# Start addresses of SBUF tiles, two more chunks on two bank pairs, and generator pairs at other chunks

## The diff under test

Two small tiles get more columns, so that the tiles behind them begin at other addresses. `wscale` stands ahead of `w1_hi`, `w1_lo`, `mlp_in`, `mlp_in_hi0`, `mlp_in_lo0`, the softmax tiles and the generator's condition; `row_rstd` stands behind all these and ahead of every other tile. In the first SwiGLU tile, chunks 5 and 6 too alternate between the two bank pairs; the first generator pair, which writes banks 2 and 3, then waits for chunk 5's product. In the looped tiles the generator pairs stand at chunks 2 and 5 of even tiles and 0, 3 and 6 of odd tiles (before: 1, 4, 7 and 2, 5), and in the tile behind the loop at 1, 4 and 7 (before: 0, 3, 6). Their number stays 16.

```diff
-            wscale=sb("wscale", [P, 8]),
+            wscale=sb("wscale", [P, 16]),
...
-        core["rows"] = [sb("row_squares", [P, T // P]), sb("row_rstd", [P, 4])]
+        core["rows"] = [sb("row_squares", [P, T // P]), sb("row_rstd", [P, 12])[:, 0:4]]
...
             if not isinstance(t, int):
-                return {f: (s.turns, (6 if s.slot(1, 2) else 3) + i) for i, f in enumerate((2, 5) if s.slot(1, 2) else (1, 4, 7))}
-            first, chunks = {0: (0, (6,)), 1: (1, (2, 6)), 6: (13, (0, 3, 6)), 7: (16, ())}[t]
+                return {f: (s.turns, (5 if s.slot(1, 2) else 3) + i) for i, f in enumerate((0, 3, 6) if s.slot(1, 2) else (2, 5))}
+            first, chunks = {0: (0, (6,)), 1: (1, (2, 6)), 6: (13, (1, 4, 7)), 7: (16, ())}[t]
...
-            return bank[2 * (f % 2) + i if s.first_tile(1) and f < 5 else i]
+            return bank[2 * (f % 2) + i if s.first_tile(1) and f < 7 else i]
...
-                doubled = s.first_tile(1) and f < 5
+                doubled = s.first_tile(1) and f < 7
...
                     pe.wait_ge(S["factors_ready"], 1)
+                    pe.wait_ge(S["g_done"], 6)
```

## The program it belongs to

```python
# layer 2, x: [64, 64, 256], t: [64, 64]
x = x + a_alpha * _attention(_ada_rmsnorm(x, t, attn_gamma_w, attn_beta_w), W_q, W_k, W_v, W_o)
return x + f_alpha * _swiglu(_ada_rmsnorm(x, t, ffn_gamma_w, ffn_beta_w), gate_w, hidden_w, out_w, out_b)

def _swiglu(x, gate_w, hidden_w, out_w, out_b):
    return jax.nn.silu(x @ gate_w.T) * (x @ hidden_w.T) @ out_w.T + out_b

# layer 3: every sequence has its own adapter weights
dWd = ((h_lang @ Wdd.T + bdd) * DELTA_SCALE).reshape(B, BN, D)
dWu = ((h_lang @ Wdu.T + bdu) * DELTA_SCALE).reshape(B, D, BN)
```

## Where the time went without the edit

| | before |
|---|---|
| median time | 760.51 us (3 runs, 760.49 to 761.48) |
| profiled execution, its own time | 760.3 us |
| its span | 758.4 us |
| PE busy | 738.4 us (97%) |
| PEld / DVE / ACT / POOL busy | 602.6 / 522.7 / 357.5 / 424.0 us |
| L1197 (gate and hidden) in the chain that ended last | 22% |
| L434 (layer 1, up) in the chain | 22% |
| L1227 (SwiGLU output) in the chain | 12% |

### Profiler output for the unedited kernel

The page is one execution under the profiler, slowest core; times in us unless marked ns, Lnnn a source line. Parts: engine busy times, 40 slices in busy tenths (PEclk is TensorE's granted clock), DMA queues, the critical chain, the costliest instruction groups (busy, mean ns, idle before and its releaser), DMA issues.

```text
span 758.4 us, 18754 instructions
## 1 busy us (share of the span) xinstructions
PE 738.4 (97%) x6756; PEld 602.6 (79%) x6756; DVE 522.7 (69%) x769; ACT 357.5 (47%) x693; POOL 424.0 (56%) x417
## 2 busy tenths in 40 slices
PE   8999999999999899999999999999999999999995
PEld 6888888888888799999987777677777776788883
DVE  3877777777789888888884564746465645543567
ACT  4444444444447678888874333323242323223454
POOL 3656656565777988999987414233333233100576
PEclk9999999999999999999999999999999999999998
DMA  8955444444432100000004455686747676696563
GB/s 246 285 106 105 105 111 103 101 107 118 118 77 52 46 3 2 3 0 0 3 3 125 155 175 180 185 263 212 218 167 222 231 220 187 207 333 252 199 220 125
DMA packets 80812, 105.58 MB, mean 139 GB/s; under 512 B 39761, under 2 KB 53297, under 8 KB 80625
## 3 DMA queue, kind: packets, MB, share of 16 engines
q1 hardware_dynamic: 79600, 103.19, 45.7%
q10 hardware_dynamic: 1152, 1.59, 0.8%
HBM read 75.09 MB, written 21.26 MB: 127 GB/s over the span
## 4 chain that ended last, share of the span: by engine, by line
PE 86%; POOL 4%; DVE 3%; issue 2%; DMA 2%; SPq 1%; ACT 1%; DVEq 0%; POOLq 0%; ACTq 0%
PE banks L1197 22%; PE banks L434 22%; PE banks L1227 12%; PE banks L1043 4%; PE banks L1248 4%; PE banks L451 4%; PE banks L1120 3%; PE banks L1078 3%; PE banks L1161 2%; PE banks L1102 2%; PE banks L1136 2%; PE banks L1851 2%; DMA x_sb<-in_x_t 2%; PE banks L1841 2%; PE banks L1830 1%
## 5 line engine op out<-in xcount | busy, mean ns | idle before, releaser
L1578 DVE TENSOR_TENSOR g<-banks,silu 128x512 f32<-128x512 f32 x64 | 44.1, 690 | 85.1 <-PE banks L1197 57.8
L1582 DVE TENSOR_TENSOR g_lo<-g,g_hi 128x512 fp32r<-128x512 f32 x64 | 54.6, 853 | 47.6 <-ACT g_hi L1418 47.6
L1412 ACT ACTIVATE silu<-banks 128x512 f32<-128x512 f32 x64 | 38.2, 596 | 101.5 <-PE banks L1197 101.5
L1418 ACT ACTIVATE g_hi<-g 128x512 fp32r<-128x512 f32 x64 | 40.4, 632 | 96.5 <-DVE g L1578 95.5
L434 PE MATMUL banks<-up_hi,xs_hi 128*128 128x512 f32 x256 | 82.0, 401 | 2.5 <-POOL xs_lo L363 1.3
L1197 PE MATMUL banks<-mlp_in_hi,w_hi 128*128 128x512 f32 x252 | 79.2, 395 | 1.2 <-ACT silu L1412 1.2
L434 PE MATMUL banks<-up_lo,xs_hi 128*128 128x512 f32 x256 | 79.4, 391 | 0.1
L434 PE MATMUL banks<-up_hi,xs_lo 128*128 128x512 f32 x256 | 79.2, 391 | 0.0
L1197 PE MATMUL banks<-mlp_in_lo,w_hi 128*128 128x512 f32 x252 | 78.7, 393 | 0.0
L1197 PE MATMUL banks<-mlp_in_hi,w_lo 128*128 128x512 f32 x252 | 78.6, 393 | 0.0
L658 DVE SCALAR_TENSOR_TENSOR h<-banks,rstd,gelu 128x512 f32<-128x512 f32 x64 | 47.9, 749 | 35.6 <-ACT gelu L551 35.5
(11 more groups left out here) (213 smaller groups left out, 1821.1 us busy)
## 6 DMA issues: line engine op xcount, KB each, us to landing
gen_hyper<-in_gen_t SPq DMA_DIRECT2D x32, 512.0 KB, 4.1
gen_made<-base_w SPq DMA_DIRECT2D x64, 256.0 KB, 4.3
adapter_w<-gen_made SPq DMA_DIRECT2D x64, 256.0 KB, 4.1
tokens<-in_x_tok SPq DMA_DIRECT2D x32, 128.0 KB, 2.3
w_stage<-in_w_t SPq DMA_DIRECT2D x32, 128.0 KB, 2.3
tokens_again<-in_x_tok SPq DMA_DIRECT2D x32, 128.0 KB, 2.2
weight_slot<-adapter_w SPq DMA_DIRECT2D x4, 1024.0 KB, 9.1
x_sb<-in_x_t SPq DMA_DIRECT2D x7, 512.0 KB, 7.1
```

The source lines that it names most:

```text
L1412: nc.scalar.activation(silu[:, f % 2, :], chunk_bank(s, f, 0)[:, :], ACT.Silu).then_inc(S["silu_done"], 1)
L1418: nc.scalar.activation(gs[0][:, f % 2, :], g[:, f % 2, :], ACT.Copy).then_inc(S["g_hi_done"], 1)
L1578: nc.vector.tensor_tensor(g[:, f % 2, :], chunk_bank(s, f, 1)[:, :], silu[:, f % 2, :], ALU.mult).then_inc(S["g_done"], 1)
L1582: nc.vector.tensor_tensor(gs[1][:, f % 2, :], g[:, f % 2, :], gs[0][:, f % 2, :].bitcast(FP32), ALU.subtract).then_inc(S["g_ready"], 1)
```

## Measured

The kernel needs nearly the same time, 0.26% less.

| | before | after |
|---|---|---|
| median time | 760.59 us (16 runs) | 758.35 us (16 runs) |
| ratio | | 0.9974, 95% interval 0.9965 to 0.9982 |
| profiled execution, own time / span | 760.3 / 758.4 us | 757.43 / 755.3 us |
| PE busy | 738.4 us | 736.0 us |
| DVE / ACT / POOL busy | 522.7 / 357.5 / 424.0 us | 525.2 / 357.4 / 428.2 us |

By the ratio the kernel became 0.26% faster: 2.0 us, with an interval from 1.4 to 2.7 (760.6 times 0.0018 and 0.0035). The two medians lie 2.24 us apart, the two profiled executions 2.9 us.

A forecast was written before the change was run, and what follows sets the result against it. The prediction took TensorE's own cadence, busy 97% of the span, as the bound. 760.5 less 0.7 (bank pair) and 4.6 (addresses) gave 755.2 us; discounting addresses a little, it said 755.8 us, range 753.0 to 760.0.

The forecast's parts named there:

- strongest way to the other side: SwiGLU and attention: operands starting at 0 are slow, buffer 0's tiles fall to 2.80 us, time 762.4 us; slower had chance 0.07.
- the address term: SwiGLU and attention matmuls: with all operands in phase modulo 64 bytes the cadence shortens, 4.6 us saved together.
- The gate and hidden sums of the four tiles that read buffer 1: SwiGLU: 12 matmuls per chunk go from 2.80 to 2.75 us, 32 x 0.05 = 1.6 us saved.
- The output sums: SwiGLU: 64 groups of 6 output matmuls save 5 ns per matmul, 1.9 us in all.
- Buffer 0's gate and hidden sums: SwiGLU tiles from buffer 0: already in phase at 2.75 us for 12 matmuls, so no saving was counted.
- Attention: Attention's output projection: about 3 ns saved on some 24 half-size matmuls in 16 tiles, 1.1 us.
- The bank pair: First SwiGLU tile: chunk 5's 1.18 us wait for silu goes, a shorter wait for g parts comes; 0.7 us saved.
- The generator pairs: SwiGLU tiles: the pairs are only moved between chunks, so they change the time by 0.
- the waits for `y_alpha`: Tiles without a pair near chunk 1: the 0.67 us wait should change tiles, not number; effect 0.

## Review

### Why the prediction was only half right

The kernel got faster for the reason that was forecast, but by 2.0 to 2.2 us where 4.7 were predicted (760.5 to 755.8 us). The measured 758.35 us lies within the range of 753.0 to 760.0.

Terms used below: a SwiGLU tile is 512 tokens in eight chunks. The even tiles read their input from buffer 0 (`mlp_in_hi0`, `mlp_in_lo0`), the odd ones from buffer 1. `w1` holds the layer's weights, and g is what the output matmuls read. Two operands are in phase where they start at the same place modulo 64 bytes. A generator pair is 16 matmuls for layer 3 that stand between two chunks.

**Main cause: the operands' start addresses.** TensorE binds here, and its cadence, the time from one matmul's start to the next one's, depends on them. With the two padded tiles alone the kernel took 758.38 us, a ratio of 0.9979 (0.9969 to 0.9989), 1.6 us less. Tiles whose stationary and moving operands had started 32 bytes apart modulo 64 went from 2.80 to 2.75 us for 12 gate and hidden matmuls and from 1.40 to 1.37 us for 6 output matmuls. With every operand at 32 instead of 0 the ratio was 0.9979 again and the cadences were the same, and with `w1` and buffer 0 at 0 and the rest at 32 they were the slow ones, 2.80 and 1.40 us. So it is the difference of the two starts and not the multiple of 64, as the prediction argued from the trace of before. Its strongest way to the other side, that an operand at 0 is slow in itself, fell with this.

**The failed step: the size of the address term.** It was put at 4.6 us, in three parts.

- The gate and hidden sums of the four tiles that read buffer 1, 1.6 us: this held, 32 chunks times 0.05 us.
- The output sums, 1.9 us for 64 groups of 6 matmuls, each taken to go from 1.40 to 1.37 us: only those of buffer 1's tiles did. Those of buffer 0's tiles went from 1.40 to 1.39, and the 16 groups behind a generator pair, in either kind, from 1.60 to 1.59. That makes 1.2 us.
- Buffer 0's gate and hidden sums were put at nothing, since their operands were in phase before and after. Yet they went from 2.75 to 2.77 us in 32 chunks, 0.6 us lost.
- Attention, 1.1 us, was carried over from the full-size matmuls to those of half the size. Its output projection went from 1.40 to 1.42 us for 12, and its key sums in the same tile from 2.80 to 2.83 us for 24. From its first matmul to the first one of SwiGLU it was 167.2 us before and 167.3 after. Nothing was gained.

Together 2.2 us of cadence by the trace, half of what was forecast. Whole tiles say the same: the last tile, from buffer 1, became 0.64 us shorter, and tiles from buffer 0 with three generator pairs and no wait went from 39.4 to 39.5 us. The time with the addresses alone says 1.6 us, with 0.8 to 2.4 as its interval.

**The bank pair, put at 0.7 us: right.** In the first SwiGLU tile two more chunks alternate between two pairs of banks. By the prediction a wait for silu, the last reader of the single gate bank, goes, and a shorter one comes. The wait of 1.18 us for silu went, and one of 0.6 us for the low part of g came. The output sums behind it start 1.13 us earlier than before; 0.2 us of this came from ahead of it (the output sums that the chain of before has at 401.40 us start at 401.21), and 0.3 us is taken back as these sums, which start fresh, take 1.66 us instead of 1.40. That leaves 0.7 us. With the bank change alone the first SwiGLU tile took 38.08 us in the profiled execution against 38.69 before, 0.6 us less; the ratio of the times, 0.9997 (0.9986 to 1.0008), is too blunt to confirm it.

**The generator pairs, put at 0: they probably cost something, and how much is not settled.** Moved alone they gave a ratio of 1.0013 (1.0004 to 1.0022), 1.0 us more, while the two medians lie 0.35 us apart. With addresses and banks changed and the pairs left in place the kernel took 757.59 us, 0.8 us under the changed kernel, and the intervals overlap.

The prediction held that the waits for `y_alpha`, VectorE's reading of the last tile's output banks, would change tiles, not number. (The 0.67 us that it gave for one is how long VectorE stands in the chain. TensorE's own wait there is 0.36 us, and 0.6 with the fresh start behind it.) With the pairs moved alone that is what the trace shows: three waits of 1.4 us in all, against three of 1.3 before. In tile 2 of the changed kernel chunk 1 took 5.22 us to chunk 2's start (471.44 to 476.66) against 4.16 for a chunk without a wait. That is 1.06 us of wait where a pair of 1.88 us had filled the time before. Waits of 0.6 to 0.7 us vanished in tiles 3 and 5. So by the profiled executions the move costs nothing; from attention's first matmul to the end the changed kernel took 531.5 us, and the one with the pairs left in place 532.4. The timed executions say that it costs. What they lose is not shown.

These waits are not of one length. Tile 3, at the same cadence and with the pairs in the same places, took 37.7 us with the bank change alone, 38.4 in the kernel before and 39.2 with `w1` and buffer 0 at 0 and the rest at 32. What differs is how VectorE and GpSimd fall against each other: in that tile the low part of g, which VectorE makes just ahead of its reading of the output banks, took 0.69 us in the first of the three and TensorE did not wait; it took 1.61 us in the second, with a wait of 0.36 us, and 2.40 in the third, with one of 1.16. With every operand at 32 it was 1.38 and 0.22. VectorE's timeline ahead of the wait in tile 2 of the changed kernel, and GpSimd's:

```profile
471.64 2.00 DVE L1583 TENSOR_TENSOR g_lo<-g,g_hi 128x512 fp32r<-128x512 f32 x1 [0.70 <-ACT g_hi L1419]
473.56 1.40 DVE L1592 SCALAR_TENSOR_TENSOR y_alpha<-banks,vecs,cond_vectors 128x512 f32<-128x512 f32 x2
```

```profile
471.18 1.91 POOL L720 TENSOR_TENSOR mlp_in<-mlp_in,cond_vectors 128x1024 f32<-128x1024 f32 x1 [0.19 <-POOL mlp_in L717]
```

The low part of g takes 0.69 us where GpSimd is idle. Here it began at 471.64, inside GpSimd's operation of 471.18 to 473.09, and ended at 473.64, 0.55 us after it; `y_alpha`, which frees the output banks, came that much later. In tile 4 it began at 549.38 us, 0.03 us before one GpSimd operation ended and 0.22 before the next began, took 0.69 us, and there was no wait. The Trainium skill says in its page "SBUF — State Buffer", section "Who interferes with whom", that a VectorE instruction with two inputs in SBUF contends with a GpSimd instruction that reads SBUF, and that whoever is second is blocked until the other is done. The trace agrees, 2.00 us against 0.69. The kernel before had the same overlap in tile 2, where the low part of g took 1.98 us, and there the pair covered it.

Put together: 1.6 us from the addresses by the time, or 2.2 by the trace; 0.6 to 0.7 from the banks; less 0.35 to 1.0 for the pairs. That is 1.2 to 2.6 us against 2.0 measured for all three. The parts fit the whole, and are not known closely enough to add up to a tenth.

### What to carry to other kernels

Where a stream of matmuls binds, compare its cadence between loops that do the same with different buffers. If it differs by 2%, look at where stationary and moving operands start modulo 64 bytes. In this kernel the full-size matmuls ran faster where the two agreed, and a small tile padded by 32 bytes brought that about. Don't extend a cadence's gain to matmuls of another size or to operands that were already in phase; count each shape from its own rows. A filler that covers a wait is part of the schedule: before moving it, ask which wait stands at the place that it leaves.

### What the runs showed that was not expected

TensorE's cadence is a settled pattern, not one number. Below are the start-to-start times in ns of the 12 gate and hidden matmuls, worked out from the trace's starts as medians over the eight chunks of tile 2 (buffer 0) and of tile 3 (buffer 1). "Both at 32" says where stationary and moving operand start modulo 64:

```
before,  buffer 0 (both at 32):        230 236 228 233 231 227 227 227 227 227 227 227
before,  buffer 1 (32 against 0):      233 234 234 234 233 234 233 234 233 234 233 235
changed, buffer 0 (both at 0):         234 231 233 236 224 231 236 228 232 231 227 227
changed, buffer 1 (both at 0):         231 226 229 232 226 229 231 225 229 231 226 229
```

In phase, a run works its way down to 227 ns, the value that layer 1 also reaches and keeps for some 16 matmuls, or goes round in a beat of three (226, 229, 232). Out of phase it stays at 233 to 235 (in the last tile, which has no pairs, at 232 and 234). The pattern carries over from one group to the next: in the changed kernel the output sums read the same g tiles and the same part of `w1` in both kinds of tile, and take 1.39 us behind buffer 0's chunks and 1.37 behind buffer 1's. The loss in buffer 0's tiles comes this way too. In all runs their own two operands agree, at 0 or at 32, and 12 gate and hidden matmuls took 2.75 us wherever the output sums between them were out of phase and 2.77 wherever these were in phase. Why buffer 0 and buffer 1, both in phase, settle into different patterns stays open. In the built programs buffer 0 and `w1` then agree modulo 128 bytes as well, while buffer 1 and `w1` are 64 bytes apart, which no run tests. Why 32 bytes matter at all is open too: no run moved a tile by another step.

Single executions of one kernel scatter by 4 us (756.43 to 760.71 us for the kernel with new addresses and bank pairs and the generator pairs left in place). Part of it arises ahead of everything that the change speeds up: over the eight profiled executions attention's first matmul began between 223.60 and 225.92 us. The latest is that same kernel's, in its execution of 760.36 us. In layer 1 TensorE waited for GpSimd 2.6 us once, against 1.3 us in two waits in the kernel before:

```profile
PE banks L434 <- POOL xs_lo L363: 2.6, 1, 2.6
```

A single profile is therefore no measure of a change of 1 us here.
